# Reordered projections, Gram matrices kept in on-chip memory, and two gate branches loaded by channel

### What does this kernel compute?

```python
q = _short_conv(x @ Wq, qc_w)          # 4 taps, causal, by channel, then SiLU
k = _short_conv(x @ Wk, kc_w)
v = _short_conv(x @ Wv, vc_w)
beta = sigmoid(x @ Wb)
# per chunk of 32 tokens and head, on L2-normed q and k:
A = -tril(kb @ k.T, -1)                # the Gram matrix of the keys, scaled
T = solve_triangular(eye - A, eye)     # one 32x32 inverse per chunk and head
u, w = T @ v, T @ kb
# scan over the chunks: attn = tril(q @ k.T); u_i = u - w @ S; o = q @ S + attn @ u_i; S += k.T @ u_i
branches = [fir(v, fir_s), fir(v, fir_l), delta_o, v]      # 3 taps, 31 taps
head_in = concat([x, mean/rms/max of each branch, branches])
w = softmax(gelu(head_in @ gW1 + gb1) @ gW2 + gb2)         # one weight per branch
o = rmsnorm(sum(w[i] * branches[i])) @ Wo
```

### Which lines change?

It has four parts. In the projections the convolution's accumulator gets three buffers, and SiLU, the transposes, the copies after them and one of the two Gram products come one block later in each engine's order; the square root of the layer norm moves from block 0 to block 1, before SiLU. The Gram matrices are still written to DRAM by window, but each window's are read back at once, during the projections, into the on-chip buffer in which the inverses are made, so that the next stage loads none; there the window loads now wait for the loads of beta, and Sqrt is ahead of Sigmoid. The values and the short FIR's rows are also stored by channel (`vT_d`), the FIR from a buffer with room for two windows; the gate loads those two branches by channel (`chT`) beside the loads by token that the mix needs, and TensorE transposes only the other two. The gate's constants are prepared at step 6 of the scan's loop and not at step 2; the branches' order in the weights is permuted to fit.

```diff
@@ -28,6 +28,7 @@
 CAP = L // NE
 R = B * NE
 NSEG = 4
+PLACED = (1, 2, 0, 3)
 SEG = L // NSEG
 EPS_LN, EPS_L2, EPS_RMS = 1e-5, 1e-6, 1e-5
...
@@ -128,7 +129,7 @@
         return stack.enter_context(self.nc.psum_tensor(name, list(shape), F32))
 
     def branch(self, n, t):
-        return (self.qkv_d[3], self.fir_d, self.delta_d, self.qkv_d[2])[n][t * P:(t + 1) * P, :]
+        return (self.fir_d, self.delta_d, self.qkv_d[3], self.qkv_d[2])[n][t * P:(t + 1) * P, :]
 
     def row(self, n, t):
...
         hT = K.sb(st, "hT", [P, 2, KT, WIN])
-        acc = K.sb(st, "acc", [P, 2, WIN])
...
         s_w, s_z = p.dma(1, 8), p.sig(1, 3)
         s_pz, s_pair, s_sq, s_qno = p.sig(), p.sig(), p.sig(WINS, KT), p.dma()
+        s_qto, s_kto, s_vto, s_sho = p.dma(WINS), p.dma(WINS), p.ring(WINS, 1, 2), p.ring(WINS, 1, 2)
         s_q, s_qe, s_qo = p.sig(), p.sig(), p.dma()
+        s_gl = p.dma(WINS)
         s_ld, s_hto, s_tmo, s_gro = p.ring(WINS, 1, 2), p.ring(WINS, 1, 2), p.ring(WINS, 3, 2), p.ring(WINS, 1, 2)
...
 
+            def chunks_back(t):
+
+                landed(sp, s_gro, t)
+                rows = WIN // (2 * CH)
+                src = K.gram_d[t * WIN:(t + 1) * WIN].rearrange("(p c i) h j -> p c (i h j)", p=rows, i=4)
+                dst = K.tinv[t * rows:(t + 1) * rows, :, :, :, :].rearrange("p u c h i -> p (u c h i)")
+                sp.dma_start(dst.rearrange("p (c x) -> p c x", x=4 * H * CH), src).then_inc(s_gl.sem, 16)
+
...
                              tm[:, t % 2, :, m // 2, :]).then_inc(s_tmo[t % 2].sem, 16)
 
             for u in range(WINS + 4):
+                if (t := turn(u, 4, WINS)) is not None:
+                    chunks_back(t)
                 if (t := turn(u, 0, WINS)) is not None:
                     if t >= 2:
                         sp.wait_ge(s_ln.sem, s_ln.at(t - 2))
                     sp.dma_start(xw[:, t % 2, :, :],
                                  a["x"][t * WIN:(t + 1) * WIN, :].rearrange("(t p) c -> p t c", p=P)).then_inc(s_ld[t % 2].sem, 16)
                 if (t := turn(u, 3, WINS)) is not None:
+                    done(sp, s_si, t, 5)
+                    at = t % 2 * WIN + FIRS - 1
+                    sp.dma_start(K.vT_d[1].rearrange("k p t -> p k t")[:, :, t * WIN:(t + 1) * WIN],
+                                 vs[:, :, at:at + WIN]).then_inc(s_vto[t % 2].sem, 16)
                     sp.wait_ge(s_ge.sem, s_ge.at(t))
...
                                  tm[:, t % 2, :, 3, :]).then_inc(s_tmo[t % 2].sem, 16)
+                    sp.dma_start(K.vT_d[0].rearrange("k p t -> p k t")[:, :, t * WIN:(t + 1) * WIN],
+                                 short[:, t % 2, :, :]).then_inc(s_sho[t % 2].sem, 16)
             sp.wait_ge(s_qe.sem, s_qe.at(0))
             sp.dma_start(K.beta_d.rearrange("(w t) h p -> (t h) w p", w=2), bT[:, :, :]).then_inc(s_qo.sem, 16)
             done(sp, s_te, WINS - 1, 1)
             sp.dma_start(K.qn_d.rearrange("(t p) h -> p t h", p=P), qn[:, :, :]).then_inc(s_qno.sem, 16)
...
             sp.wait_ge(s_qo.sem, s_qo.at(0))
             sp.wait_ge(s_qno.sem, s_qno.at(0))
             sp.wait_ge(s_qto.sem, s_qto.at(WINS - 1))
...
                 if m // 2 == 1 and t >= 1:
                     act.wait_ge(s_gm.sem, s_gm.at(t - 1))
                 if m // 2 == 2:
+                    slot_free(act, s_vto, t)
                     if t >= 2:
                         act.wait_ge(s_sh.sem, s_sh.at(t - 2))
...
-                act.activation(sil[:, m, :], acc[:, m % 2, :], ACT.Silu).then_inc(s_si.sem, 1)
+                    act.activation(vs[:, m - 4, at:at + WIN], acc[:, m % 3, :], ACT.Silu)
+                act.activation(sil[:, m, :], acc[:, m % 3, :], ACT.Silu).then_inc(s_si.sem, 1)
 
             def square(t, m):
...
                         done(act, s_pr, t, m)
-                        done(act, s_si, t, m - 2)
+                        done(act, s_si, t, m - 3)
                         at = t % 2 * WIN + TAPS - 1
                         if t >= 1 and t % 2 == 0:
                             done(act, s_ev, t - 1, m)
                             carry = nil[:, :] if t % NW == 0 else proj[:, m, 2 * WIN:2 * WIN + TAPS - 1]
                             act.activation(proj[:, m, 0:TAPS - 1], carry, ACT.Copy)
                         act.activation(proj[:, m, at:at + WIN], pP[:, m % 2, :], ACT.Copy)
-                        act.activation(acc[:, m % 2, :], pP[:, m % 2, :], ACT.Copy, scale=cw[:, m, TAPS - 1:TAPS]).then_inc(s_ev.sem, 1)
-                    if (t := turn(u, 2 + (m < 1), WINS)) is not None:
-                        silu(t, (m - 1) % NM)
+                        act.activation(acc[:, m % 3, :], pP[:, m % 2, :], ACT.Copy, scale=cw[:, m, TAPS - 1:TAPS]).then_inc(s_ev.sem, 1)
+                    if m == 1 and (t := turn(u, 1, WINS)) is not None:
+                        act.wait_ge(s_va.sem, s_va.at(t))
+                        act.activation(mv[:, t % 2, :, 1], mv[:, t % 2, :, 1], ACT.Sqrt).then_inc(s_sd.sem, 1)
+                    if (t := turn(u, 2 + (m < 2), WINS)) is not None:
+                        silu(t, (m - 2) % NM)
                         if m in (2, 3):
                             square(t, m - 2)
-                    if m == 0 and (t := turn(u, 3, WINS)) is not None:
+                    if m == 2 and (t := turn(u, 3, WINS)) is not None:
                         act.wait_ge(s_gm.sem, s_gm.at(t))
                         slot_free(act, s_gro, t)
                         for h in range(2):
@@ -426,9 +449,6 @@
                         modulate(t, m - 3)
                     if m in (4, 5) and (t := turn(u, 3, WINS)) is not None:
                         keep_short(t, m - 4)
-                    if m == 0 and (t := turn(u, 1, WINS)) is not None:
-                        act.wait_ge(s_va.sem, s_va.at(t))
-                        act.activation(mv[:, t % 2, :, 1], mv[:, t % 2, :, 1], ACT.Sqrt).then_inc(s_sd.sem, 1)
 
         def on_dve():
...
                         dve.tensor_copy(btok[:, t * NT:(t + 1) * NT, :].rearrange("p n h -> p (n h)"),
                                         pB[:, 0:NT * H]).then_inc(s_be.sem, 1)
-                    if (t := turn(u, 2 + (m < 3), WINS)) is not None:
-                        keep_tokens(t, (m - 3) % NM)
+                    if (t := turn(u, 2 + (m < 4), WINS)) is not None:
...
                     if (t := turn(u, 2 - (m + 2 >= NM), WINS)) is not None:
                         project(t, (m + 2) % NM)
-                    if (t := turn(u, 2 + (m < 2), WINS)) is not None:
-                        to_tokens(t, (m - 2) % NM)
+                    if (t := turn(u, 2 + (m < 3), WINS)) is not None:
+                        to_tokens(t, (m - 3) % NM)
                     if m in (2, 3) and (t := turn(u, 1, WINS)) is not None:
                         channels_first(t, m - 2)
-                    if m in (4, 5) and (t := turn(u, 2, WINS)) is not None:
-                        gram(t, m - 4)
+                    if m in (5, 0) and (t := turn(u, 2 + (m < 1), WINS)) is not None:
+                        gram(t, (m - 5) % NM)
                     if m in (3, 4) and (t := turn(u, 3, WINS)) is not None:
                         short_to_tokens(t, m - 3)
...
-                if t >= 1:
-                    pool.wait_ge(s_ts.sem, s_ts.at(t - 1))
+                slot_free(pool, s_sho, t)
+                if t >= 2:
+                    pool.wait_ge(s_ts.sem, s_ts.at(t - 2))
                 for n in range(FIRS):
-                    dst = short[:, k, :] if n == 0 else part[:, :]
...
         amat = K.sb(st, "amat", [P, NS, CH, CH])
-        tinv = K.sb(st, "tinv", [P, 2, CH, H, CH])
+        tinv = K.tinv
...
@@ -688,6 +709,7 @@
                     rest = (WPB - 1) * NEW
                     sp.dma_start(K.fir_d[b * L + rest:(b + 1) * L, c], vwin[0:L - rest, b, WPB - 1, c]).then_inc(s_fo.sem, 16)
 
+            sp.wait_ge(s_b.sem, s_b.at(0))
             sp.wait_ge(s_vz.sem, s_vz.at(0))
             load_windows(0)
             sp.wait_ge(s_bz.sem, s_bz.at(0))
...
         def on_act():
-            act.dma_start(flat, K.gram_d.rearrange("t h j -> (t h j)").rearrange("(p x) -> p x", p=P)).then_inc(s_a.sem, 16)
             for h in range(H):
                 for u in range(2):
                     src = bass.AP(K.beta_d.tensor, K.beta_d.offset + h * P + u * CH,
@@ -713,10 +734,10 @@
             for b in range(B):
                 r = slice((b ^ 1) * CH, (b ^ 1) * CH + CH)
                 act.dma_start(K.rqt[r, :, :], K.qn_d[b * L:(b + 1) * L, :].rearrange("(c i) h -> i c h", i=CH)).then_inc(s_q.sem, 16)
+            act.wait_ge(s_d.sem, s_d.at(0))
+            act.activation(coef[:, :, :], coef[:, :, :], ACT.Sqrt).then_inc(s_sq.sem, 1)
             act.wait_ge(s_b.sem, s_b.at(0))
             act.activation(bs[:, :, :], bs[:, :, :], ACT.Sigmoid).then_inc(s_sg.sem, 1)
-            act.wait_ge(s_d.sem, s_d.at(0))
-            act.activation(coef[:, :, :], coef[:, :, :], ACT.Sqrt).then_inc(s_sq.sem, 1)
```

(79 more changed lines are left out.)

23 lines of the change are left out of this document (11 added, 12 removed).

### Where does the old version spend its time?

One profiled execution on the slowest core, in us unless ns is written; L12 is line 12 of the kernel. 1 busy time (PEld: TensorE's weight loads), 2 busy tenths in 40 slices (PEclk: granted clock), 3 DMA queues, 4 the chain that ended last, 5 costly groups with the idle time before them and its releaser, 6 DMA issues. The chain is left out here.

```text
span 1965.4 us, 46097 instructions
## 1 busy us (share of the span) xinstructions
PE 1382.1 (70%) x17598; PEld 1004.8 (51%) x17598; DVE 1393.2 (71%) x3157; ACT 1016.3 (52%) x1945; POOL 485.3 (25%) x373
## 2 busy tenths in 40 slices
PE   3688887888028516999999999999998972004950
PEld 2354455555028505766677666676766552003840
DVE  3688888888099932467777777777777756996146
ACT  0567666676013200256777777777778850003740
POOL 0244455445200000002111111111112210005776
PEclk8898888988568755599999999999998955556985
DMA  7344434443996571665555556555534110602776
GB/s 112 102 153 139 142 131 161 161 140 127 163 221 149 147 186 38 163 160 131 144 143 147 146 147 146 147 147 147 147 99 116 51 57 11 214 0 74 193 212 208
DMA packets 459097, 266.55 MB, mean 136 GB/s; under 512 B 237825, under 2 KB 441729, under 8 KB 458369
## 3 DMA queue, kind: packets, MB, share of 16 engines
q1 hardware_dynamic: 425040, 226.62, 43.3%
q0 software_dynamic: 6288, 20.98, 4.0%
q10 hardware_dynamic: 27552, 16.00, 3.7%
HBM read 151.07 MB, written 112.43 MB: 134 GB/s over the span
## 5 line engine op out<-in xcount | busy, mean ns | idle before, releaser
L1060 POOL TENSOR_TENSOR pr<-br,wk 128x1024 f32<-128x1024 f32 x64 | 135.7, 2120 | 761.5 <-DVE two L1311 597.6
L450 DVE SCALAR_TENSOR_TENSOR acc<-proj,cw,acc 128x512 f32<-128x512 f32 x288 | 271.1, 942 | 58.7 <-ACT acc L414 50.7
L517 PE MATMUL pP<-hT,wqkv 128*128 128x512 f32 x384 | 216.8, 694 | 65.1 <-ACT acc L414 50.5
L1859 ACT ACTIVATE hgT<-pT,scT 128x128 f32<-128x128 f32 x128 | 51.3, 453 | 185.6 <-PE pT L1839 185.6
L804 PE MATMUL pf<-vwin,band 128*96 128x88 f32 x512 | 79.3, 334 | 91.7 <-DMA band<-taps_d 91.7
L517 PEld LDWEIGHTS pP<-hT,wqkv 128*128 128x128 f32 x384 | 74.5, 215 | 131.3 <-issue 56.6
L1477 PE MATMUL pM<-bT,w1b 128*128 128x512 f32 x256 | 135.6, 657 | 0.0
L1160 DVE SCALAR_TENSOR_TENSOR xx<-pU,nrk,kv 128x128 f32<-128x128 f32 x256 | 77.4, 344 | 79.7 <-PE pU L1368 75.3
L804 PEld LDWEIGHTS pf<-vwin,band 128*96 128x96 f32 x512 | 78.4, 198 | 92.5 <-issue 48.6
L1368 PEld LDWEIGHTS pU<-state,kq 64*64 64x64 f32 x2048 | 85.0, 148 | 51.7 <-issue 48.5
L1095 ACT ACTIVATE bT<-pX 128x512 f32<-128x512 f32 x128 | 76.4, 597 | 64.7 <-PE pX L1435 64.5
(11 more groups left out here) (252 smaller groups left out, 3626.6 us busy)
## 6 DMA issues: line engine op xcount, KB each, us to landing
qkv_d<-tm SPq DMA_DIRECT2D x48, 512.0 KB, 3.0
qk_d<-sil SPq DMA_DIRECT2D x32, 512.0 KB, 3.7
kv<-qkv_d SPq DMA_DIRECT2D x128, 128.0 KB
br<-qkv_d SPq DMA_DIRECT2D x128, 128.0 KB, 3.0
xw<-in_x SPq DMA_DIRECT2D x16, 512.0 KB, 4.9
hT_d<-hT SPq DMA_DIRECT2D x16, 512.0 KB, 4.3
band<-taps_d SPq DMA_DIRECT2D x128, 64.0 KB, 2.1
qT<-qk_d SPq DMA_DIRECT2D x64, 128.0 KB
```

The lines of the kernel that those rows point to most:

```text
L450: dve.scalar_tensor_tensor(acc[:, m % 2, :], proj[:, m, at:at + WIN], cw[:, m, tap:tap + 1], acc[:, m % 2, :], ALU.mult, ALU.add).then_inc ...
L517: i = pe.matmul(pP[:, m % 2, :], wqkv[:, k, m // 2, (m % 2) * P:(m % 2 + 1) * P], hT[:, t % 2, k, :], start=(k == 0), stop=(k == KT - 1))
L1060: pool.tensor_tensor(pr[:, :, :, :, :].rearrange("p k h n d -> p (k h n) d"), groups(t), wk[:, t // GT % 2, t % GT, :, :, :].rearrange("p ...
```

### How long did it take before?

| | us |
|---|---|
| median of 3 runs | 1977.62 (1974.85 to 1979.06) |
| the profiled execution's own time | 1967.17 |
| its span in the profile | 1965.4 |
| VectorE busy | 1393.2 (71%) |
| TensorE busy, matmuls | 1382.1 (70%) |
| ScalarE busy | 1016.3 (52%) |
| GpSimd busy | 485.3 (25%) |

### Faster or slower?

New time over old: 0.9696, so faster.

The changed kernel takes 1914.26 us in the median of four runs (1910.91 to 1922.87). Timed beside it, the kernel before takes 1976.23 us. The ratio is 0.9696, with a 95% interval of 0.9662 to 0.9729: 62.0 us faster, where 104 were forecast. The profiled execution took 1911.64 us, with a span of 1909.9; the kernel before has 1965.4, so the two profiled executions are 55.5 us apart and not 62.0, for the executions of one kernel scatter by that much and more.

The account below looks back on a forecast made before the run. No single engine was taken to bound the span, so stages were judged separately, with TensorE bounding the scan. 30 + 27 + 12 + 40 = 109 us, less about 5: 1977.6 - 104 = 1874 us, range 1838 to 1922.

Parts of the forecast that it names:

- the transposes that left TensorE's queue in the scan: Scan: TensorE bounds it, half its branch transposes go (44 us busy), nearly all of that shows: 40 us.
- the gate's constants: Scan's start: TensorE waits 13.0 us for the last constant, which by step 6 has landed: 12 us.
- The rival in the forecast: Gate: loads by channel, 1.8 us per tile, hold it up; 115 us over 64 tiles, about 1989 us; chance of slower 0.03.
- The re-ordered projections: Projections: a third accumulator and later square root let ScalarE run ahead; at most 47 us over 16 windows, counted as 30.
- VectorE's wait of 2.9 us per window: Projections: VectorE's wait for ScalarE's copies, 32.1 us in the stretch, to be taken away while VectorE's order stays serial.
- The inverses: Stage after the projections: VectorE's chain starts sooner without the Gram wait, but ends near the long FIR: 27 us.
- the wait of 27.7 us for the Gram matrices: Start of the inverses: VectorE's first wait before its chain, claimed to go.
- the forecast's second wait: Start of the inverses: VectorE's 11.6 us for ScalarE's coefficients, said to wait for beta, which must still arrive.

### Why was the prediction right on the time, and wrong on where it comes from?

**What made the kernel faster.** The main cause is the transposes that left TensorE's queue in the scan. From 1000 to 1200 us of the kernel before, TensorE was busy for 190 of 200 us, and over the whole scan the 256 transposes that went were 44 us of its work. With these transposes put back in the place of the loads by channel, the changed kernel took 1960.2 us instead of 1914.3: 46 us, or 40 by the ratios to the kernel before (0.990 and 0.970). ScalarE's copies, 38 us of its busy time, went and came back with them and were not tested apart. The forecast had 40, on the reasoning that work taken from the engine that is busy for 95% of a stage shows nearly whole. That step held. The second cause is the gate's constants, prepared four steps later in the scan's loop, when their weights have landed. With them early again the kernel took 1927.6 us and the wait came back with 13.8 us: 13.4 us, where the forecast had 12 and the trace before a wait of 13.0; by the ratios it is 7 us, good to about 9 either way. Together that is 59.3 of the 62.0 us measured, or 47 of 60 by the ratios, and the rest is inside the noise. The rival in the forecast, that loads by channel hold up the gate, did not come about: TensorE is busy for 191 of 200 us in the same stretch, a load by channel lands 3.1 us after its issue in the median, and no wait for those loads stands among TensorE's waits.

**The re-ordered projections: 30 us forecast, nothing measured.** The step was that ScalarE running ahead takes away VectorE's wait of 2.9 us per window; that VectorE's own work stays as long as it is was taken for granted. The first holds in part: that wait fell from 32.1 to 19.2 us in 11 windows. The second is what failed. With SiLU one block later, GpSimd does the second half of the short FIR while VectorE normalises the rows, and the four normalisations of a window take 3.93 us instead of 1.38. In 11 windows the normalisation went from 15.2 to 43.6 us of busy time and the taps from 189.7 to 177.2, so VectorE was busy for 12.5 us more in 300, as much as it no longer waited (12.9). With the old order put back the kernel took 1914.0 us, the same. That the order has a value of its own is shown by a pair of runs in which GpSimd does its FIR on 8 of 512 columns only: 1831.0 us with the new order, 1857.1 with the old, 26 us. And with one wait added, so that GpSimd's second half starts after the normalisation, the changed kernel took 1890.6 us, 23.7 less. So the forecast had the size of the order's own effect about right, and left out that an engine's instructions get longer when another engine's are moved beside them. The Trainium skill (SBUF — State Buffer, Who interferes with whom) says that VectorE and GpSimd share a pair of ports as an exclusive lock, and names `tensor_scalar` in its two-port mode and, beside a GpSimd instruction that reads SBUF, VectorE instructions with two inputs in SBUF as those that contend. This case's traces agree: 0.41 to 1.03 us for the one, and for the taps 0.75 us with GpSimd cut down against 0.95 in the kernel before. The longest of each, 1.43 and 1.83 us, are close to the time alone and one GpSimd operation of 1.04 us after the other (0.41 + 1.04 = 1.45, 0.75 + 1.04 = 1.79), which fits a lock that is held for a whole instruction; no run isolates the lock.

**The inverses: 27 us forecast, nothing measured.** The step was that the wait of 27.7 us for the Gram matrices is followed by 11.6 us for ScalarE's coefficients, so that without the first the chain starts as much sooner. The reciprocal that starts it stands at 542.4 us before and 542.7 after. The two were no sum: in the kernel before ScalarE was issuing loads from the barrier at 517 us to 538.9, beside the Gram load, and only then came to the coefficients. So the forecast's second wait was not beta's, whose last load was issued at 522.6 us and took at most 12.8 to land; it was mostly ScalarE's issuing, which ran beside the first wait and not behind it. In the changed kernel two ends stand in the place of the load. The stage's barrier came 11 us later, at 528 us: the queries' norms, 8,192 packets of 16 bytes, are the last store of the projections, issued 3.4 us later than before, behind the stores by channel and the last Gram load, and they took 21.8 us to land instead of 14.1. And ScalarE has twelve loads to issue, 12.7 us from the barrier, ahead of the square root that VectorE needs. With the barrier still at 517 us and the 14.5 us that the changed kernel takes from it to the reciprocal, the gain would have been about 11 us and not 27 (an estimate from these rows, not run). With the norms stored by window and four of the loads issued after the square root, the barrier came at 512.9 us and the reciprocal at 519.9. Even then a third end was there, TensorE's small product behind four groups of the long FIR (11.0 us), and the elimination started 14.4 us sooner; the kernel took 1906.1 us, 8.2 less, or 14 by the ratios. The two edits were not run apart. The kernel without the Gram load and without the other added transfers was not run either.

**The sum.** 40 + 12 for the scan's stage came as 46 + 13 (by the ratios 40 + 7); 30 + 27 for the two stages ahead of it came as nothing. The forecast of 1874 us lies 40 us too low, and the measured 1914 us lies in its range, which ends at 1922, only because the range allowed for half of the gains to fail: for those two stages that is luck and not insight.

### What carries over to other kernels?

Take work from the engine that is busy nearly all the time: that gain can be read from the trace before, and the forecast of it came within a sixth. A gain from a new order on several engines can't be read from waits alone; look also at what GpSimd will be doing beside VectorE's instructions afterwards, and compare the mean duration of the same instruction before and after. Where a wait ends at a load, look for the next end behind it (a barrier, an engine's issuing, a product at the back of another engine's queue) before counting the wait as gain. And before a difference of 10 us between two traces is explained, look at the same stretch in other traces of the same code: one execution can have had the faster clock there.

### What was not expected of the hardware?

- VectorE beside GpSimd: the same 128x256 `TENSOR_SCALAR` took 0.41 us alone and up to 1.43 beside GpSimd's 128x512 operations, and the 128x512 taps 0.75 alone and up to 1.83. Doing GpSimd's work on 8 of 512 columns, with every wait in place, took 83 us (4.4%) off the kernel; the granted clock was higher as well, 1.00 instead of 0.88 from 250 to 350 us, and its share was not separated.
- Issuing a load can hold an engine for long: in the kernel before four loads of 32 KB in 16-byte runs held ScalarE's queue for 15.66 us, and for 7.48 us in the changed kernel. The DMA engines had moved 354 to 414 GB/s from 520 to 530 us in the first, and 24 to 133 from 530 to 540 in the second; that this is the reason was not tested.
- The same first steps of the scan ran at either level of TensorE's clock, 2.4 GHz (granted 1.00) or 1.2 GHz (0.50). In six runs with the same code there the granted clock was 0.50 for the first 60 us, though TensorE was busy for 8.4 to 9.3 of every 10 us (read in the run with the norms' store by window), and the gate's constants came 45.2 or 45.3 us after the scan's start. In the changed kernel's own trace it was 0.73 and 1.00 in the second and third 10 us, and they came after 39.1. What decides between the two was not found.
